# Latent attention beside a ternary feed-forward: another order of the products on TensorE and of the copies on ScalarE

### Which function is being tuned?

```python
x = x + jnp.tanh(g_xattn[0]) * _L0_xattn_ref(...)     # causal attention, 16 heads of 8
x = x + jnp.tanh(g_ffn[0]) * _L0_ffn_ref(...)         # 8 experts, the top 2
x = x + jnp.tanh(g_xattn[1]) * _L1_xattn_ref(ctx_1024, _layernorm(x, axis=-1), mask, ...)
x = x + jnp.tanh(g_ffn[1]) * _L1_ffn_ref(_layernorm(x, axis=-1), w_gate, w_up, w_down)

# _L1_xattn_ref: 16 heads of 64; keys and values from the context and the latents
q = (ln @ Wq)...; kv = jnp.concatenate([xn @ Wkv, ln @ Wkv], axis=1)
qn = rmsnorm(q, qn_g) * scale; kn = rmsnorm(k, kn_g)
attn = softmax(where(mask, einsum('bhid,bhjd->bhij', qn, kn), max_neg))
return einsum('bhij,bhjd->bhid', attn, v)... @ Wout + bout

# _L1_ffn_ref: _bitlinear rounds its input to 127 levels and its weights to -1, 0, 1
gate = silu(_bitlinear(x, w_gate)); up = _bitlinear(x, w_up)
return _bitlinear(gate * up, w_down)
```

### Which lines change?

TensorE's work of one step is split and reordered. Before: ternary turn, up and gate; query or odd key turn; values' output; latents' turn; output product; even key turn; values; ternary down and hidden turn; query and key products; probabilities' turn; scores. After: query or odd key turn; values' output; ternary turn, up, gate and down; latents' turn; even key turn; values; query and key products; ternary hidden turn; probabilities' turn; scores. In a step with an output product the query and key products come first, then the values, then the output product. ScalarE runs the attention's early part ahead of the ternary part, and the latents' copy (`zT`) moves into that early part, ahead of squares and `probsT`. VectorE's residual addition of the output moves to the end of the attention's part, and the ternary `swish` to the very end of the step.

```diff
@@ perceiver.scalar
             act.copy(v[...], ps_vp[:]).then_inc(v_copied, 1)
         if live(s, 5, G) and (s - 5) % 2 == 0:
             copy_keys(act, s - 5)
+        if live(s, 2, G) and (s - 2) % 4 == 0:
+            t, b = (s - 2) // 4, ((s - 2) // 4) % 2
+            act.wait_ge(z_turned, t + 1)
+            if t >= 2:
+                act.wait_ge(z_l_done, t - 1)
+            for src, places in enumerate((slice(0, 4, 3), slice(1, 3))):
+                act.activation(zT[:, b, places, :], ps_t[...], ACT.Identity, ...).then_inc(zT_done, 1)
+
+    def scalar_rest(act, s):
         if live(s, 3, G):
             (squares, then probsT, as before)
         if live(s, 2, G) and (s - 2) % 4 == 0:
-            (wait for z_turned, the two activations into zT)
             act.wait_ge(zT_done, 2 * (t + 1))
             act.copy(z_h[:, b], zT[:, b]).then_inc(z_h_done, 1)
@@ perceiver.vector
-        (x_done: xres += tanh * ps_t, ahead of the statistics and the sums of squares)
+        (the same, behind them)
@@ perceiver: TensorE
+    def tensor_turn(pe, s):
+        (query turn or odd key turn; values' output)
+
+    def tensor(pe, s):
+        (latents' turn)
+        if live(s, 5, G) and (s - 5) % 2 == 0:
+            turn_keys(pe, s - 5)
+        if out_tile(s) is None:
+            values(pe, s)
+            queries_and_keys(pe, s)
+        else:
+            queries_and_keys(pe, s)
+            values(pe, s)
+            t = out_tile(s)
+            pe.wait_ge(o_copied, 4 * (t + 1))
+            if t + 3 > NT:
+                pe.wait_ge(x_done, t)
+            else:
+                pe.wait_ge(kT_copied, 4 * (t + 3))
+            for u in range(H1 // 2):
+                pe.matmul(ps_t[:, 0:P], oT[...], w_out[:, u, :], start=(u == 0), stop=False)
+            pe.matmul(ps_t[:, 0:P], c.ones_row[:], b_out[:], start=False, stop=True).then_inc(y_made, 1)
@@ ternary
-    EARLY, LATE = (TURN, UP, GATE), (DOWN, TURN_H)
+    EARLY, LATE = (TURN, UP, GATE, DOWN), (TURN_H,)
@@ ternary: swish moves from vector to the end of vector_late
@@ build, ScalarE
             for s in range(tern.steps):
+                perc.scalar(act, s)
                 tern.scalar(act, s)
-                perc.scalar(act, s)
+                perc.scalar_rest(act, s)
                 tern.scalar_late(act, s)
@@ build, TensorE
             for s in range(tern.steps):
+                perc.tensor_turn(pe, s)
                 tern.tensor(pe, s, tern.EARLY)
                 perc.tensor(pe, s)
                 tern.tensor(pe, s, tern.LATE)
                 perc.tensor_rest(pe, s)
```

More of the change, by code:

```diff
@@ L1101, in scalar @@
             copy_keys(act, s - 5)
+        if live(s, 2, G) and (s - 2) % 4 == 0:
[4 more added lines that the diff above has]
+            for src, places in enumerate((slice(0, 4, 3), slice(1, 3))):
+                act.activation(zT[:, b, places, :], ps_t[:, src * P:(src + 1) * P].rearrange("p (q n) -> p q n", q=2),
+                               ACT.Identity, bias=columns[:, 2 + src:3 + src],
+                               scale=columns[:, src:src + 1]).then_inc(zT_done, 1)
+    def scalar_rest(act, s):
         if live(s, 3, G):
@@ L1116, in scalar @@
             t, b = (s - 2) // 4, ((s - 2) // 4) % 2
[L1117 to L1123, removed]
             act.wait_ge(zT_done, 2 * (t + 1))
@@ L1184, in vector @@
                                          ALU.min, ALU.mult).then_inc(kq_normed, 1)
[L1185 to L1189, removed]
         if live(s, 0, G) and s % 4 == 0:
@@ L1203, in vector @@
                                AX.X).then_inc(reduced, 1)
+        t = out_tile(s)
+        if t is not None:
+            dve.wait_ge(y_made, t + 1)
+            dve.scalar_tensor_tensor(xres[:, t, :], ps_t[:, 0:P], c.tanhs[:, 1:2], xres[:, t, :],
+                                     ALU.mult, ALU.add).then_inc(x_done, 1)
     def three(pe, out, s_h, s_l, cols):
@@ L1220, in turn_keys, with values, queries_and_keys @@
         mm.then_inc(k_turned, 1)
-    def tensor(pe, s):
+    def values(pe, s):
+        if live(s, 7, G):
+            g = s - 7
+            t, quarter = g // 4, g % 4
+            first = W_KV + INNER + quarter * QUARTER
+            if g >= 2:
+                pe.wait_ge(o_copied, g - 1)
+            elif g >= 1:
+                pe.wait_ge(v_copied, g)
+            for q in range(2):
+                mm = three(pe, ps_vp[:, q * QUARTER:(q + 1) * QUARTER], keys_of(z_h, t, q), keys_of(z_l, t, q),
+                           slice(first, first + QUARTER))
+            mm.then_inc(v_made, 1)
+    def queries_and_keys(pe, s):
+        if live(s, 3, G):
+            g = s - 3
+            t, half, quarter = g // 4, (g // 2) % 2, g % 4
+            if g % 4 == 0:
+                pe.wait_ge(z_l_done, t + 1)
+            for keys, n in products(g):
+                out = ps_kq[n % 3]
+                if n >= 3:
+                    pe.wait_ge(kq_normed, n - 2)
+                if keys:
+                    first = W_KV + quarter * QUARTER
+                    for q in range(2):
+                        mm = three(pe, out[:, q * QUARTER:(q + 1) * QUARTER], keys_of(z_h, t, q), keys_of(z_l, t, q),
+                                   slice(first, first + QUARTER))
+                else:
+                    first = W_Q + half * HALF
+                    mm = three(pe, out[:], latents_of(z_h, t), latents_of(z_l, t), slice(first, first + HALF))
+                mm.then_inc(kq_made, 1)
+    def tensor_turn(pe, s):
         if s == 0:
@@ L1262, in tensor @@
             pe.transpose(ps_t[:, P:2 * P], z[:, b, :], c.ident[:]).then_inc(z_turned, 1)
-        t = out_tile(s)
-        if t is not None:
+        if live(s, 5, G) and (s - 5) % 2 == 0:
[6 more added lines that the diff above has]
+            values(pe, s)
+            t = out_tile(s)
             pe.wait_ge(o_copied, 4 * (t + 1))
@@ L1273, in tensor @@
             pe.matmul(ps_t[:, 0:P], c.ones_row[:], b_out[:], start=False, stop=True).then_inc(y_made, 1)
[L1274 to L1287, removed]
-    def tensor_rest(pe, s):
[L1290 to L1307, removed]
+    def tensor_rest(pe, s):
         if live(s, 8, G):
@@ L1342, in perceiver @@
     stage.norm_context = norm_context
-    stage.softmax, stage.vector, stage.tensor, stage.tensor_rest = softmax, vector, tensor, tensor_rest
+    stage.softmax, stage.vector, stage.scalar_rest = softmax, vector, scalar_rest
+    stage.tensor_turn, stage.tensor, stage.tensor_rest = tensor_turn, tensor, tensor_rest
     stage.x_done, stage.first_out, stage.last_out = x_done, OUT_LAG + 3, LAST_OUT
@@ L1609, in vector @@
                                      ALU.mult, ALU.add).then_inc(x_done, 1)
-        t = tile(s, GATE)
-        if t is not None:
-            dve.wait_ge(tanh_done, t + 1)
-            if t >= 1:
-                dve.wait_ge(hid_done, t)
-            dve.scalar_tensor_tensor(swish[:], tanh_g[:], 1.0, bank_of(t)[:], ALU.add, ALU.mult).then_inc(swish_done, 1)
     def vector_late(dve, s):
@@ L1624, in vector_late @@
             dve.tensor_scalar(hq[:, t % 2], hr[:], ROUND, LEVELS, ALU.subtract, ALU.min).then_inc(hq_done, 1)
+        t = tile(s, GATE)
+        if t is not None:
+            dve.wait_ge(tanh_done, t + 1)
+            if t >= 1:
+                dve.wait_ge(hid_done, t)
+            dve.scalar_tensor_tensor(swish[:], tanh_g[:], 1.0, bank_of(t)[:], ALU.add, ALU.mult).then_inc(swish_done, 1)
     stage = Stage()
```

### Where does the old version spend its time?

The page is one execution under the profiler, slowest core; times in us unless marked ns, Lnnn a source line. Parts: engine busy times, 40 slices in busy tenths (PEclk is TensorE's granted clock), DMA queues, the critical chain, the costliest instruction groups (busy, mean ns, idle before and its releaser), DMA issues.

```text
span 402.6 us, 9378 instructions; the slowest of 8 cores (395.6 to 402.6 us)
## 1 busy us (share of the span) xinstructions
PE 310.7 (77%) x3251; PEld 227.5 (57%) x3279; DVE 277.2 (69%) x690; ACT 250.5 (62%) x660; POOL 195.3 (49%) x232
## 2 busy tenths in 40 slices
PE   1889897314999996177789899899888998876752
PEld 1456567212777774045566677676667666655621
DVE  3378775884797775154768777788788786855554
ACT  1488775432666662137678978969688796775232
POOL 5678864306333300566745657656575464511130
PEclk9999996555999998559799999999999999999865
DMA  7433133561122331000000000000000000000000
GB/s 172 154 100 101 51 99 98 148 182 40 41 55 54 55 34 33 26 2 14 8 9 2 14 2 15 3 15 2 2 22 2 2 7 2 8 2 2 7 7 22
DMA packets 12228, 16.22 MB, mean 40 GB/s; under 512 B 1955, under 2 KB 9254, under 8 KB 12182
## 3 DMA queue, kind: packets, MB, share of 16 engines
q1 hardware_dynamic: 9718, 12.53, 11.2%
q0 software_dynamic: 1248, 2.56, 3.6%
q10 hardware_dynamic: 1216, 0.53, 0.5%
HBM read 13.05 MB, written 2.56 MB: 39 GB/s over the span
## 4 chain that ended last, share of the span: by engine, by line
PE 60%; ACT 12%; DVE 11%; issue 10%; POOL 2%; DMA 2%; another core or an unknown queue 0%; ACTq 0%; DVEq 0%; POOLq 0%
PE bank L1271 4%; PE bank L1208 4%; PE bank L844 4%; PE bank L843 4%; PE bank L1209 4%; PE bank L1314 4%; PE bank L845 4%; PE bank L1207 4%; PE bank L1219 3%; PE bank L1335 3%; PE bank L1239 3%; PE bank L871 2%; ACT perceiver_kT L1070 2%; ACT perceiver_qT L1083 2%; ACT perceiver_zT L1121 2%
## 5 line engine op out<-in xcount | busy, mean ns | idle before, releaser
L1062 POOL TENSOR_TENSOR perceiver_rnorm<-perceiver_square_sums,half_pow 128x8 f32<-128x8 f32 x48 | 79.1, 1657 | 35.3 <-DVE perceiver_square_sums L1202 35.1
L1093 ACT ACTIVATE probs<-bank,perceiver_neg_peak 128x128 f32<-128x128 f32 x128 | 45.3, 372 | 2.6 <-DVE perceiver_neg_peak L1133 2.5
L1202 DVE TENSOR_REDUCE perceiver_square_sums<-perceiver_squares 128x8 f32<-128x512 f32 x48 | 31.8, 682 | 21.5 <-ACT perceiver_squares L1108 21.5
L1208 PE MATMUL bank<-w_l,perceiver_z_h 128*128 128x256 bf16 (+1 forms) x144 | 42.9, 298 | 3.3 <-POOL perceiver_z_l L1056 2.6
L1209 PE MATMUL bank<-w_h,perceiver_z_l 128*128 128x256 bf16 (+1 forms) x144 | 42.7, 296 | 0.0
L823 POOL DMA_INDIRECT experts_rows_blk<-z_out,row_of x23 | 22.2, 965 | 37.4 <-PE bank L853 25.9
L1207 PE MATMUL bank<-w_h,perceiver_z_h 128*128 128x256 bf16 (+1 forms) x133 | 38.4, 289 | 2.1 <-DVE oT L1141 2.1
L1181 DVE SCALAR_TENSOR_TENSOR perceiver_qk_n<-perceiver_rnorm,bank 128x512 f32<-128x512 f32 x48 | 31.7, 681 | 5.8 <-POOL perceiver_rnorm L1062 5.5
L1108 ACT ACTIVATE perceiver_squares<-bank 128x512 f32<-128x512 f32 x48 | 27.9, 608 | 9.6 <-PE bank L1209 8.7
L1044 POOL DMA_INDIRECT perceiver_expert_y<-sorted_y,slot x16 | 16.3, 1018 | 23.9 <-DMA sorted_y<-experts_rows_blk 20.2
L1141 DVE COPY oT<-bank 128x256 f32<-128x256 f32 x32 | 13.6, 424 | 19.8 <-PE bank L1250 19.7
(11 more groups left out here) (249 smaller groups left out, 885.1 us busy)
## 6 DMA issues: line engine op xcount, KB each, us to landing
attention_raw<-split_w SPq DMA_DIRECT2D x16, 480.0 KB, 3.6
sorted_y<-experts_rows_blk SPq DMA_DIRECT2D x23, 64.0 KB, 1.5
ternary_raw<-tern_w SPq DMA_DIRECT2D x1, 768.0 KB, 6.7
z_out<-z_rows SPq DMA_DIRECT2D x8, 64.0 KB, 2.9
perceiver_w_out<-perc_out SPq DMA_DIRECT2D x1, 512.0 KB
out<-xres SPq DMA_DIRECT2D x8, 64.0 KB, 1.5
experts_rows_blk<-z_out,row_of POOLq DMA_INDIRECT x23, 2.9
ctx_rows<-ctx ACTq DMA_DIRECT2D x1, 320.0 KB, 5.5
```

What stands on the lines that cost most here:

```text
L1062: pool.tensor_tensor(rnorm[:, b], square_sums[:, b], c.half_pow[:, 0:8], ALU.pow).then_inc(rnorm_done, 1)
L1093: act.activation(probs[:, b, u], scores[:, u // 2, u % 2, :], ACT.Exp, bias=neg_peak[:, b, u:u + 1], accum_out=sums[:, b, u:u + 1]).then_i ...
L1202: dve.reduce_sum(square_sums[:, b], squares[:, b].rearrange("p (h d) -> p h d", d=D1), AX.X).then_inc(reduced, 1)
L1208: pe.matmul(out, s_h, w_l[:, cols], start=False, stop=False)
```

### What were the times without the change?

| | |
|---|---|
| time, median of 3 | 405.89 us (404.95 to 406.55) |
| profiled execution | 404.31 us; span of its slowest core 402.6 us |
| PE (TensorE) busy | 310.7 us, 77% |
| DVE (VectorE) busy | 277.2 us, 69% |
| ACT (ScalarE) busy | 250.5 us, 62% |
| POOL (GpSimd) busy | 195.3 us, 49% |

### What did the forecast say?

TensorE was taken to set the pace, busy 17.90 of 20 us. Its removable waits summed to 12.2 us at most; about two thirds, 8 us, counted as won from 406 us gave 398 us, range 392 to 405.

### Did it help?

The kernel now needs 2.9% less time.

| | before | after |
|---|---|---|
| time, median | 406.03 us (404.95 to 406.55, 4 runs) | 393.98 us (392.78 to 395.13, 4 runs) |
| ratio | | 0.9706, 95% interval 0.9662 to 0.9749 |
| slowest core of the profiled execution | 402.6 us | 391.0 us |
| mean span of the eight cores | 399.6 us | 387.7 us |

What follows compares the result with a forecast made beforehand.

Steps and rivals of the forecast that it cites:

- TensorE paces this stage and only waits can be won: Interleaved attention and ternary stage: TensorE busy 17.90 of 20 us, about 2.1 us in 20 to win; no work added.
- the output product's wait for ScalarE's key copy (4.4 us): TensorE before the output product: 4.4 us over the stage, long because gate product and tanh came ahead of the key copy.
- The latents' copies ahead of the squares: TensorE's query turn waited 3.0 us for the latents' copy, ScalarE's last work in the step; moving it earlier could remove that.
- The feared price of the early copies: Two latents' copies, 0.82 us, delay squares and probabilities' copy: up to 6.6 us lost over eight tiles; slower had chance 0.10.
- The ternary products as fillers: Moved ternary work covers TensorE's waits: hidden units' turn 2.2 us, ternary input's turn 1.6, about a third of key turn's 2.9.
- a third of the 12.2 us would turn into other waits on a full ScalarE: ScalarE's queue is nearly full in steps with two normed products, so only about two thirds, 8 us, comes back.
- the tail stays as it is: Kernel's end, where each engine waits for one chain, was expected unchanged, like the start and the experts.
- the undiscounted sum, 12.2 us: TensorE's removable waits in the stage: 4.4 + 3.0 + 2.2 + 1.6 + 1.0 us, the most that could be won.
- The parts nearly add up: The five waits in the stage were added, all taken to lie on the path, as the chain goes through these copies.

### Why was the prediction right in its direction and too cautious in its size?

I forecast 398.0 us (392 to 405), faster with 0.77; the kernel takes 393.98 us, 12 us less than the 406 before. The main cause is that TensorE, which paces this stage, hardly waits any more: in the stretch from the third tile's latents' turn to the seventh tile's output product (the woven stretch) the mean core needs 155.8 instead of 169.8 us for the same instructions.

- **That TensorE paces this stage and only waits can be won: right in the main.** A full woven tile (output product to output product) went from 24.84 to 21.95 us, with TensorE's busy time nearly the same (22.09 and 21.83 us): its idle time fell from 2.75 to 0.12 us. Over the whole woven stretch of one core 12.6 of 14.5 us are idle time and 1.9 us busy time, which the forecast had not counted.
- **That the output product's wait for ScalarE's key copy (4.4 us) was the largest term: right in rank, too small in size for this stage.** Tanh and rounding of the ternary sublayer stood ahead of that copy on ScalarE, and TensorE waited 1.0 us in a full tile. Moved behind products and values, with VectorE's addition behind its sums, and nothing else changed, the output product made the woven stretch 6.7 us shorter and the tail 2.1 us longer; the ratio of the slowest core was 0.9831 (6.9 us), the mean span 4.4 us less. Put back in the changed kernel together with that addition, it cost 4.8 us (0.9824 against 0.9706) and 6.2 us in the woven stretch, although the wait for the key copy came back with only 0.2 us a tile. So the step mis-sized was "what the place of the output product costs is TensorE's wait before it". The output product, 2.4 us long, also stood ahead of the values' products, and ScalarE, which copies these, stood idle for 2.0 us a tile, 11.8 us over the stretch. With the output product moved, alone or in the whole change, this wait is gone or nearly so (0.8 us on one core, 1.9 us on another); with it put back it is 11.5 us again.
- **The latents' copies ahead of the squares: right.** Counted 3.0 us; put back alone they cost 3.5 us by the ratio (0.9791, with an interval that just overlaps the changed kernel's) and 3.9 us in the woven stretch, and TensorE waited up to 0.6 us seven times before the query turn, 4.5 us in all. The feared price of the early copies, 0.82 us a tile for what stands behind, did not appear: what was lost without them is about the wait itself.
- **The ternary products as fillers: right.** Counted 2.2 + 1.6 + 1.0 = 4.8 us; the whole ternary part put back lengthened the woven stretch by 5.1 us, with waits for the hidden units, the ternary input and the query copy returning. In whole-kernel time only 0.34% could be seen, inside the uncertainty.
- **That a third of the 12.2 us would turn into other waits on a full ScalarE: wrong.** This is the step that made the forecast 4 us too slow. In the woven stretch the waits that the forecast listed fell from 12.6 to 1.3 us (core 6), and no new ones of their size came. ScalarE is busy 19.47 of 21.95 us in a full tile, 89%, and yet TensorE idles 0.12 us. ScalarE was short of time before partly because it waited 2.0 us a tile for TensorE's values' products, and the same change removed that.
- **That the tail stays as it is: wrong.** From the seventh output product to the end the mean core takes 28.4 instead of 26.1 us, which hid part of the gain. The ternary gate product now stands behind the values' output, which waits for a ScalarE copy of its own, and swish stands behind the rounding. On one core TensorE then idles 2.53 instead of 1.75 us for swish, and the last output product, 1.95 us long before, takes 3.16 us at a granted clock of 0.60. With the old order of ternary products and swish from that step on, and the woven tiles left as changed, the tail was 26.6 us on the mean; the ratio was 0.9648, with an interval (0.9586 to 0.9709) that overlaps the changed kernel's. Why the clock falls there on some cores and not on others stays open.
- **That the undiscounted sum, 12.2 us, is so near to the 12 us measured is luck.** The woven stretch gave 14.0 us, more than was counted at most, and the tail took 2.3 us back that were counted as nothing.
- **The parts nearly add up.** This the forecast assumed. In the woven stretch the costs of undoing them one by one are 6.2, 3.9 and 5.1 us, 15.2 together, against 14.0 for the whole. With one traced execution each, and cores of one execution 3 us apart, the difference is not to be read.

The Trainium skill, Perfetto Trace Analysis, "Optimization Strategy", says to find the gaps on the engine in question, see which semaphore and which instruction ends them, and make those start sooner or end faster. Here the trace agrees: the list of TensorE's waits named the places that the change then emptied for the most part, and its sum, 12.2 us, was nearer to the 14.0 measured in the woven stretch than my discounted 8.

### What carries over to other kernels?

When one engine paces a stage, put long work that nobody near waits for (here an output product of 2.4 us) at the end of its step, and on the feeding engines put first what the pacing engine wants next. Look at the feeding engine's waits too: here ScalarE idled 2.0 us a tile behind that product, which the list of TensorE's own waits does not show. Don't discount a gain because the feeding engine is nearly full; follow its queue for one step and see whether its copies come in time. Look at the tail by itself: there the products that fill the gaps in the full pipeline are missing, and the order that won 14.0 us in the woven stretch lost 2.3 us.

### What was not expected of the hardware?

The granted clock of TensorE at the end of the kernel is not the same on all cores for the same program. In the kernel before, the distance between the last two output products was 6.29 us on four cores, and 7.8 to 7.9 us on the others. In the changed kernel it was 8.6 to 9.3 us on all. In core 6 of the changed kernel the windows from 363 us on show it (columns as above):

```profile
363.00:365.00 2.00, 0.14 (x1) 0.00 (x0) 1.23 (x6) 1.39 (x2) 0.57 (x1) 1.00 0.00 0
365.00:367.00 2.00, 1.33 (x6) 1.28 (x7) 1.29 (x4) 0.00 (x0) 0.00 (x0) 0.55 0.00 0
367.00:369.00 2.00, 2.00 (x13) 2.00 (x12) 0.93 (x5) 0.00 (x0) 0.78 (x3) 0.60 0.00 0
```

TensorE did almost nothing for 2 us, the granted clock of the next stretches was 0.55 and 0.60 while it had work again, and the output product took 1.2 us longer than at full clock. In the kernel before, core 4, with an idle time of 1.76 us ahead of the same output product:

```profile
379.50:381.50 2.00, 1.64 (x8) 1.65 (x9) 1.82 (x5) 0.00 (x0) 0.33 (x1) 0.66 0.00 0
381.50:383.50 2.00, 2.00 (x11) 1.86 (x9) 0.43 (x3) 0.00 (x0) 1.24 (x4) 0.50 0.00 0
```

There it took 3.58 us. On core 6 of the same kernel the idle time was 1.75 us, the clock stayed at 1.00 and the output product took 1.95 us. The Trainium skill, TensorE: Matmul & The Clock Gate, "The HAM clock gate", says that the throttled state is the default and that activity releases it, with 1.2 and 2.4 GHz as the two states. The trace agrees on the two levels: the stretches show 0.50, 1.00 or a mixture. That the idle time ahead decides the fall these runs do not show, as the two cores had the same. A wait of the pacing engine can thus cost more than its length: where the clock fell behind it, 1.2 to 1.6 us more for this one product.
